# Attention denominators on 32 rows per quarter of the tokens, with reciprocals taken in place and moved by small transfers

## The diff under test

The denominators of token tile t (128 tokens, all 16 heads, twice) are now written to rows 32t to 32t + 31 of the bank, so that the bank needs only 128 columns: 32 matmuls of 128 columns in place of 8 of 512. VectorE clips the 128x128 tile, takes reciprocals of it as it stands, rounds it to a high part, and makes a tile whose rows hold, by a constant column that is 0 or -1, either the reciprocal or its rest. Four transfers on the SyncE queue, each of 32 rows of 128 numbers, set the four tiles side by side in `z` (32 rows, 512 columns); the other rows of `z` are zero throughout. Both groups of transposes on TensorE and the copy on ScalarE are gone. The selection matrix follows the new rows. In every engine's order of work several calls also change places: the last five gate projections and the transposes of x stand at the start of the loop body instead of its end, and the first gate projection comes behind the denominators.

```diff
@@ constants
-                col = 2 * (j // 4) + s + 4 * copy
-                sel[DW * (j % 4) + col, h // 2, D * (h % 2):D * (h % 2) + D] = 1.0
-                denmask[D * s:D * s + D, j, col] = 1.0
-    parts = [sel.reshape(P, -1), denmask.reshape(P, -1)]
+                sel[H * copy + h, h // 2, D * (h % 2):D * (h % 2) + D] = 1.0
+                denmask[D * s:D * s + D, j, H * copy + h] = 1.0
+    parts = [sel.reshape(P, -1), denmask.reshape(P, -1), -(np.arange(P).reshape(P, 1) % DW // H)]
@@ sync
+            def move_z(b):
+                if isinstance(b, int) and b == 0:
+                    sp.wait_ge(z_zero, 1)
+                need(sp, zrows_ready, b, 1, 1)
+                for t in range(NT):
+                    sp.dma_start(z[0:DW, P * t:P * t + P].bitcast(F32),
+                                 z_rows[DW * t:DW * t + DW, :].bitcast(F32)).then_inc(z_ready, 16)
+
             def body(b, par, two):
                 load_x(b + 1)
                 load_residual(b - 1, 1 - par)
+                move_z(b)
                 if two:
                     store(b - 2)
@@ tensor
-                for half in range(2):
-                    for j in range(4):
-                        c = 4 * half + j
-                        mm = pe.matmul(ybank[2][DW * j:DW * j + DW, :], ksum_w[:, c, :], q[:, c, :],
-                                       start=half == 0, stop=half == 1, tile_position=(0, DW * j),
+                for c in range(NC):
+                    for t in range(NT):
+                        mm = pe.matmul(ybank[2][DW * t:DW * t + DW, 0:P], ksum_w[:, c, :], q[:, c, P * t:P * t + P],
+                                       start=c == 0, stop=c == NC - 1, tile_position=(0, DW * t),
                                        skip_group_check=True)
                 mm.then_inc(den_ready, 1)
-
-            def transpose_den(b):
-                need(pe, den_out, b, 1, 1)
-                transposes(ybank[2], lambda t: den[:, P * t:P * t + P]).then_inc(den_tr, 1)
-
-            def transpose_z(b):
-                need(pe, zt_ready, b, 1, 1)
-                transposes(ybank[2], lambda t: zt[:, t, :, :].bitcast(F32)).then_inc(z_tr, 1)
...
                 if c == 0:
-                    need(pe, z_ready, b, 1, 1)
+                    need(pe, z_ready, b, 16 * NT, 16 * NT)
...
             def body(b, par, two):
+                project_g(b - 1, 1 - par, 3)
+                transpose_x(b)
+                project_g(b - 1, 1 - par, 4)
+                project_g(b - 1, 1 - par, 5)
+                project_g(b - 1, 1 - par, 6)
+                project_g(b - 1, 1 - par, 7)
                 project_k(b, par, 0)
                 broadcast_z(b - 1, 0, ybank[2:4])
...
                 denominators(b)
                 tail_attn(b - 1)
+                project_g(b, par, 0)
                 project_g(b, par, 1)
                 project_g(b, par, 2)
-                transpose_den(b)
-                project_g(b, par, 3)
-                transpose_x(b + 1)
-                project_g(b, par, 4)
-                project_g(b, par, 5)
-                transpose_z(b)
-                project_g(b, par, 6)
-                project_g(b, par, 7)
@@ scalar
-            def take_z(b):
-                need(act, z_tr, b, 1, 1)
-                need(act, zb_ready, b, NC, 0)
-                act.activation(z[:, :], ybank[2][:, :], ACT.Copy).then_inc(z_ready, 1)
@@ vector
             def take_den(b):
                 need(dve, den_ready, b, 1, 1)
-                need(dve, den_tr, b, 1, 0)
-                dve.tensor_scalar(den[:, :], ybank[2][:, :], 1e-6, None, ALU.max).then_inc(den_out, 1)
+                dve.tensor_scalar(den[:, :], ybank[2][:, 0:P], 1e-6, None, ALU.max).then_inc(den_out, 1)
 
             def reciprocals(b):
-                need(dve, den_tr, b, 1, 1)
-                cols = ybank[2][:, :].rearrange("p (t g w) -> p t g w", t=NT, w=DW)
-                recip = cols[:, :, :, 8:12]
-                dve.reciprocal(recip, cols[:, :, :, 0:4]).then_inc(zt_step, 1)
-                need(dve, zt_step, b, 2, 1)
-                need(dve, z_tr, b, 1, 0)
-                dve.tensor_copy(zt[:, :, :, 0:4], recip).then_inc(zt_step, 1)
-                need(dve, zt_step, b, 2, 2)
-                dve.tensor_tensor(zt[:, :, :, 4:8], recip, zt[:, :, :, 0:4].bitcast(F32),
-                                  ALU.subtract).then_inc(zt_ready, 1)
+                need(dve, den_out, b, 1, 1)
+                dve.reciprocal(recip[:, :], den[:, :]).then_inc(recip_ready, 1)
+
+            def split_z(b):
+                need(dve, recip_ready, b, 1, 1)
+                dve.tensor_copy(z_hi[:, :], recip[:, :]).then_inc(zhi_ready, 1)
+                need(dve, zhi_ready, b, 1, 1)
+                need(dve, z_ready, b, 16 * NT, 0)
+                dve.scalar_tensor_tensor(z_rows[:, :], z_hi[:, :].bitcast(F32), is_rest[:, 0:1], recip[:, :],
+                                         ALU.mult, ALU.add).then_inc(zrows_ready, 1)
...
                 take_den(b)
+                reciprocals(b)
                 moments_attn(b - 1)
-                reciprocals(b)
+                split_z(b)
                 residual1(b - 1, 1 - par)
```

More of the change, by code:

```diff
@@ L81, in kbank @@
             return ybank[i % 4] if isinstance(b, int) and b == 0 else ybank[i % 2]
-        cst = sb("cst", [P, 2 * P + NC * P + NC * DW])
+        cst = sb("cst", [P, 2 * P + NC * P + NC * DW + 1])
         ident, shift = cst[:, 0:P], cst[:, P:2 * P]
         sel_f = cst[:, 2 * P:2 * P + NC * P]
-        denmask = cst[:, 2 * P + NC * P:]
+        denmask = cst[:, 2 * P + NC * P:2 * P + NC * P + NC * DW]
+        is_rest = cst[:, 2 * P + NC * P + NC * DW:]
         sel = sb("sel", [P, NC, P], F32R)
@@ L239, in _ @@
             load_x(1)
+            move_z(0)
             body(1, 1, False)
@@ L247, in _ @@
             load_residual(B - 1, 1)
+            move_z(B - 1)
             store(B - 2)
@@ L407, in numerators @@
                         need(pe, gz_ready, b, NC, NC)
+                    else:
+                        need(pe, th_ready, b, NC, NC)
+                        need(pe, den_out, b, 1, 1)
                 else:
@@ L502, in first @@
                 centre("k", 0)
+                centre("k", 1)
                 transpose_x(0)
-                centre("k", 1)
+                centre("q", 0)
                 project_k(0, 0, 0)
@@ L508, in first @@
                 project_k(0, 0, 3)
-                centre("q", 0)
                 project_k(0, 0, 4)
+                centre("q", 1)
+                centre("g", 0)
                 project_k(0, 0, 5)
+                project_k(0, 0, 6)
                 add_ktx(0, 0)
-                centre("q", 1)
-                project_k(0, 0, 6)
                 project_k(0, 0, 7)
+                centre("g", 1)
                 add_ktx(0, 1)
                 add_ktx(0, 2)
-                centre("g", 0)
-                centre("g", 1)
+                add_ktx(0, 3)
                 project_q(0, 0, 0)
                 project_q(0, 0, 1)
-                add_ktx(0, 3)
                 centre("v", 0)
+                add_ktx(0, 4)
+                add_ktx(0, 5)
                 project_q(0, 0, 2)
@@ L526, in first @@
                 centre("v", 1)
-                add_ktx(0, 4)
+                add_ktx(0, 6)
                 project_q(0, 0, 4)
@@ L538, in first @@
                 project_g(0, 0, 0)
+                denominators(0)
                 project_g(0, 0, 1)
-                denominators(0)
-                transpose_x(1)
                 project_g(0, 0, 2)
[L543 to L549, removed]
-            def body(b, par, two):
+            def body(b, par, two):
+                project_g(b - 1, 1 - par, 3)
[4 more added lines that the diff above has]
+                project_g(b - 1, 1 - par, 7)
                 project_k(b, par, 0)
@@ L575, in body @@
                 project_q(b, par, 0)
+                project_q(b, par, 1)
                 add_ktx(b, 4)
+                numerators(b - 1, 1, ybank[2:4])
                 add_ktx(b, 5)
-                project_q(b, par, 1)
+                project_q(b, par, 2)
                 add_ktx(b, 6)
[L580 to L583, removed]
                 if two:
                     tail_k(b - 2)
+                project_q(b, par, 3)
                 numerators(b - 1, 2, ybank[2:4])
+                project_q(b, par, 4)
                 project_out(b - 1, 0)
                 project_out(b - 1, 1)
+                add_ktx(b, 7)
+                project_q(b, par, 5)
+                project_out(b - 1, 2)
                 if two:
                     tail_r(b - 2)
-                project_q(b, par, 4)
-                project_q(b, par, 5)
                 numerators(b - 1, 3, ybank[2:4])
@@ L610, in body @@
                 tail_attn(b - 1)
+                project_g(b, par, 0)
                 project_g(b, par, 1)
                 project_g(b, par, 2)
-                transpose_den(b)
```

(241 more changed lines are left out.)

85 lines of the change are left out of this document (35 added, 50 removed).

## The program it belongs to

```python
q = elu(x @ Wq) + 1;  k = elu(x @ Wk) + 1;  v = x @ Wv;  g = sigmoid(x @ Wg + bg)
kv = einsum('bhnd,bhne->bhde', k, v)
k_sum = k.sum(axis=-2)
z = 1.0 / clip(einsum('bhnd,bhd->bhn', q, k_sum), 1e-06)   # one number for each head and token
out = einsum('bhnd,bhde->bhne', q * SCALE, kv) * z[..., None] * g
attn = out @ Wo
```

## Baseline

| | before |
|---|---|
| time, median of 3 runs | 393.33 us (392.52 to 393.8) |
| profiled execution, its own time | 392.86 us |
| span of the profile | 391.0 us |
| TensorE matmul busy | 365.7 us (94%) |
| VectorE busy | 282.9 us (72%) |
| ScalarE busy | 268.3 us (69%) |
| GpSimd busy | 230.0 us (59%) |
| TensorE in the chain that ended last | 85% |

### Its profile

The page is one execution under the profiler, slowest core; times in us unless marked ns, Lnnn a source line. Parts: engine busy times, 40 slices in busy tenths (PEclk is TensorE's granted clock), DMA queues, the critical chain, the costliest instruction groups (busy, mean ns, idle before and its releaser), DMA issues.

```text
span 391.0 us, 6894 instructions
## 1 busy us (share of the span) xinstructions
PE 365.7 (94%) x1933; PEld 239.6 (61%) x1933; DVE 282.9 (72%) x713; ACT 268.3 (69%) x481; POOL 230.0 (59%) x250
## 2 busy tenths in 40 slices
PE   2999999999999999999999999999999999999934
PEld 1656665766656765666656765666656765664512
DVE  6698498658866787768866787768866787578665
ACT  1775986569665895678765896669765987468531
POOL 1453368626765576556775576566775567525933
PEclk9999999999999999999999999999999999999958
DMA  8400100100000200002000200002000100001001
GB/s 312 111 0 3 54 2 0 56 1 1 2 2 1 80 3 1 2 14 68 0 0 0 80 0 0 0 0 83 1 2 0 54 3 1 2 0 54 2 2 54
DMA packets 16491, 10.22 MB, mean 26 GB/s; under 512 B 2000, under 2 KB 15824, under 8 KB 16464
## 3 DMA queue, kind: packets, MB, share of 16 engines
q1 hardware_dynamic: 16176, 9.12, 7.9%
q10 hardware_dynamic: 288, 0.79, 0.6%
HBM read 7.80 MB, written 2.10 MB: 25 GB/s over the span
## 4 chain that ended last, share of the span: by engine, by line
PE 85%; DVE 7%; ACT 3%; issue 2%; DMA 2%; POOL 0%; DVEq 0%; SPq 0%; ACTq 0%; POOLq 0%
PE bank L259 21%; PE bank L260 18%; PE bank L261 18%; PE bank L416 8%; PE bank L265 5%; PE bank L379 4%; PE bank L401 3%; DVE k L1185 2%; PE bank L342 2%; PE bank L447 2%; DMA tail<-in_L_attn_Wk_dram 2%; PE bank L451 2%; PE bank L456 2%; ACT e L776 1%; PE bank L468 1%
## 5 line engine op out<-in xcount | busy, mean ns | idle before, releaser
L1619 POOL TENSOR_TENSOR o_lo<-gate_out,o_hi 128x512 fp32r<-128x512 f32 x64 | 80.9, 1286 | 38.9 <-ACT o_hi L820 38.8
L1613 POOL TENSOR_TENSOR k_lo<-k,k_hi 128x512 fp32r<-128x512 f32 x64 | 82.2, 1305 | 35.7 <-ACT k_hi L782 28.6
L790 ACT ACTIVATE e<-bank,minus 128x512 f32<-128x512 f32 x64 | 43.1, 686 | 27.0 <-PE bank L261 26.8
L1191 DVE SCALAR_TENSOR_TENSOR q<-e,bank 128x512 f32<-128x512 f32 x64 | 42.4, 681 | 26.4 <-ACT e L790 26.3
L820 ACT ACTIVATE o_hi<-gate_out 128x512 fp32r<-128x512 f32 x64 | 40.3, 630 | 28.8 <-DVE gate_out L1240 19.3
L1234 DVE SCALAR_TENSOR_TENSOR gate_out<-gate_out,bank 128x512 f32<-128x512 f32 x64 | 41.8, 682 | 12.6 <-PE bank L401 12.4
L1240 DVE TENSOR_TENSOR gate_out<-gate_out,bank 128x512 f32<-128x512 f32 x64 | 41.6, 681 | 10.2 <-PE bank L416 10.1
L1185 DVE SCALAR_TENSOR_TENSOR k<-e,bank 128x512 f32<-128x512 f32 x64 | 42.8, 685 | 8.1 <-ACT e L776 7.5
L801 ACT ACTIVATE gate_out<-bank,bias 128x512 f32<-128x512 f32 x64 | 43.4, 693 | 7.0 <-PE bank L261 6.7
L776 ACT ACTIVATE e<-bank,minus 128x512 f32<-128x512 f32 x64 | 42.8, 685 | 7.3 <-PE bank L261 6.2
L1580 POOL TENSOR_TENSOR var_eps<-mv,eps 128x4 f32<-128x4 f32 x29 | 5.8, 200 | 57.6 <-DVE mv L1115 57.6
(11 more groups left out here) (144 smaller groups left out, 788.0 us busy)
## 6 DMA issues: line engine op xcount, KB each, us to landing
x_in<-in_L_attn_x_dram SPq DMA_DIRECT2D x8, 256.0 KB, 3.1
x_res<-in_L_attn_x_dram SPq DMA_DIRECT2D x8, 256.0 KB, 3.2
out_dram<-y_out SPq DMA_DIRECT2D x7, 256.0 KB, 2.3
cst<-in_consts_dram ACTq DMA_DIRECT2D x1, 640.0 KB, 6.1
tail<-in_L_attn_Wk_dram SPq DMA_DIRECT2D x1, 512.0 KB, 6.3
tail<-in_L_attn_Wq_dram SPq DMA_DIRECT2D x1, 512.0 KB, 6.8
tail<-in_L_attn_Wg_dram SPq DMA_DIRECT2D x1, 512.0 KB, 7.6
tail<-in_L_attn_Wv_dram SPq DMA_DIRECT2D x1, 512.0 KB, 8.5
```

The costliest lines, as they stand in the source:

```text
L790: act.activation(e[:, c % RING, :], ybank[c % 2][:, :], ACT.Exp, bias=minus1[:, 0:1]).then_inc(eq_ready, 1)
L1191: dve.scalar_tensor_tensor(q[:, c, :], e[:, c % RING, :], 1.0, ybank[c % 2][:, :], ALU.min, ALU.max).then_inc(q_ready, 1)
L1613: pool.tensor_tensor(k_lo[:, i % RING, :], k[:, i % RING, :], k_hi[:, i % RING, :].bitcast(F32), ALU.subtract).then_inc(klo_ready, 1)
L1619: pool.tensor_tensor(o_lo[:, c % RING, :], o[:, c, :], o_hi[:, c % RING, :].bitcast(F32), ALU.subtract).then_inc(olo_ready, 1)
```

## Forecast, written ahead of the run

TensorE, busy for 94% of the span, was taken to bound the kernel. Gains of 4.2 us less stalls of 1.6 and 0.5 gave 2.1, plus about one from reordering: 3.2 us faster, 390.1 us, range 386.3 to 394.4 us.

## Measured

Change in run time: -1.6%.

| | before | after |
|---|---|---|
| median | 393.11 us (4 runs) | 386.87 us (386.33 to 387.76, 4 runs) |
| ratio after to before | | 0.9843, 95% interval 0.9817 to 0.9869 |
| span of the profile | 391.0 us | 385.3 us |
| TensorE matmul busy | 365.7 us | 361.6 us |
| VectorE busy | 282.9 us | 284.1 us |

What follows compares the result with a forecast made beforehand.

Steps and rivals of the forecast that it cites:

- the reordering may return about one more: Whole kernel: the changed order of work may give about 1 us more, on top of 2.1 us, making 3.2 us.
- 2.1 us from the denominators: All eight elements: 4.2 us of TensorE time gained, less 1.6 us and 0.5 us of stalls, leaves 2.1 us.
- The cost of short matmuls: TensorE denominators: 64 short matmuls at 0.034 us each take 2.2 us, 0.35 us more than the 16 recorded before.
- The removed transposes: TensorE, each element: two groups of four transposes go, 0.44 us per group, so 0.88 us saved.
- The arrival of `z`: Denominators to first spreading matmul: `z` needs 7.2 to 8 us, against about 7.3 us of other TensorE work.
- The stall of 0.2 us for each element: TensorE waiting for `z`: about 0.2 us for each element, and about 0.5 us at the last one.
- The way named as the strongest to a slower kernel: Four transfers land 1.3 us late per element, TensorE waiting in order: 10 us lost against 4 gained, near 399 us.
- ScalarE's copy: ScalarE, each element: the removed copy was not on the path, so no gain was counted for it.

## Review

### Why the prediction was right in its direction and half in its size

**Main cause.** About half of the 6.2 us comes from the order of the first element's work, and about half from the removed transposes, which pay only in the new order. The whole change, of which the diff is a cut, also moves calls of the first and the last element on every engine.

The first half has nothing to do with denominators: the old kernel with only the order of the first element's work changed took 390.2 us, 3.2 us less (2.0 to 4.0). Its trace shows 1.9 us less from the first matmul to the first products of keys and values (kv products). In the kernel before, the chain of waits holds no TensorE work between 13.1 and 31.7 us; it runs through ScalarE and VectorE, with VectorE's fills of weight rows among the pieces. In the new order it stays on TensorE there. That the fills are the reason is argued from this chain; calls on several engines moved together.

For the second half, the transposes were put back into the changed kernel, with all else as changed: it took 390.5 us, so their removal is worth 3 to 4 us. Neither the new order nor the new method pays in the middle elements by itself. With the transposes put back, five middle periods (a period runs from one element's kv products to the next's) took 219.70 us, as in the kernel before (219.71); without them they took 217.27. And the new method put into the old order of work made the kernel slower, 407.4 us against 393.3, and still 397.6 us once its last transfers stood ahead of a late store in the SyncE queue, with 5.3 us of waiting for `z` left.

**The step that failed: "the reordering may return about one more".** That term was mis-sized. The forecast had 2.1 us from the denominators and about 1 us from the order; the order of the first element alone measured 3.2 us, and with the transposes put back the changed kernel was still 2.8 us faster than before. The chain of waits of the kernel before would have shown it: between 13.1 and 31.7 us TensorE is not on it, and the change moves calls of just this stretch, among them a fill of value weights (`wv_aug`), which now runs ahead of the first keys. The prediction read only the middle elements. What is left for the denominators, about 3 us against the forecast's 2.1, came out near by errors that cancel, as the next paragraphs tell.

**The cost of short matmuls.** Forecast 2.2 us for 64 of them, by the nearest short ones; measured 1.89 us, 0.04 above the 16 long ones instead of 0.35. This left 0.84 us of removed TensorE time for each element.

**The removed transposes.** Counted in full (0.88 us); they paid about half. The middle period fell by 0.48 us, not by 0.84: with the transposes gone the gate projections come closer together, and the seventh waits for ScalarE to empty its bank, 0.26 us and a slower restart of 0.11 us. With the transposes put back this wait vanishes, and the period is only 0.53 us longer. The forecast's net for a middle element, 0.33 us, was below the measured 0.48 us and yet near, by luck: too dear matmuls (0.31 us) and a stall for `z` that did not come (0.2 us) stood against a wait for gates that it did not see (0.37 us).

**The arrival of `z`.** The estimate of 7.2 to 8 us was a little long: about 7.0 us from the end of the denominators to the last landing. The stall of 0.2 us for each element did not come, since 7.5 us of other work cover it; the last element waits 0.5 us, as forecast. The way named as the strongest to a slower kernel, transfers that TensorE waits for in order, is what happened with the old order, where 13.1 us of such waits were measured. The 8.5 us at the last element came from a late store ahead of the transfers in the queue, not from their landing time; in the changed kernel the same store leaves before `z` is ready. Those of the middle elements, 0.2 to 0.4 us in most, went when one gate projection and the reciprocals were moved to cover them.

**ScalarE's copy was rightly put off the path:** put back, it left the time at 387.1 us, as one later wait absorbed it.

**What stays open:** covering `z` by moving one gate projection and the reciprocals took the waits for `z` out of the middle elements, yet left the period at 44.3 us, as the moved projection had covered another wait (a hole of 0.27 us). Which other move in the body lets the removed transposes pay, for a period of 43.7 us, was not isolated.

### What to carry to other kernels

When a diff changes a method and also the order of work, price the order by itself, the first and the last element included: walk the chain of waits there and ask which of its links the diff moves. Work taken off a busy engine pays in full only where nothing else waits behind it; look for what the removed instructions were covering. Transfers added to a queue that is served in order inherit the longest wait ahead of them, so put those that compute waits for in front of stores whose data may come late.

### What the runs showed of the hardware that was not expected

Short matmuls in four column groups cost hardly more than long ones: 64 recorded denominator matmuls of 128 columns take 1.89 us, 29.5 ns each, and 16 of 512 columns take 1.85 us. The 64 weight loads that go with the short ones, 110 ns each and 7 us in all, overlap one another and the matmuls, and span 1.69 us.

The Trainium skill (TensorE: Matmul & The Clock Gate, "Back-to-back issue gap") has, for a matmul apart from its weight load, 134 cycles for 128 columns and 518 for 512, so that by estimate four quarters would cost 3% more than one whole. The ratio of this trace agrees, with 2%. For streams of weight loads and matmuls the same section gives about 81 ns for 128 columns and 131 for 512, by which four quarters would cost about 2.5 times one whole (an estimate). This stream, in fp32 and four column groups, shows nothing of that.

A reciprocal of 128x128 from SBUF to SBUF took 0.95 us where one of 128x64 from PSUM to PSUM took 0.57, not twice as long. A transfer of 16 KB within SBUF landed after 1.8 us and one of 256 KB to DRAM after 2.4 us. The Trainium skill (DMA: Bandwidth & Descriptors, "Anatomy of one DMA — SWDGE (gpsimd) path") gives for GpSimd's path about 2.0 us of fixed cost plus the bytes over 436 GB/s, by estimate 2.04 and 2.6 us. These rows of the SyncE queue lie 0.2 us below that.
